# Fewer VectorE instructions in the block inverse of a delta-rule loop

**Profiler page.** One profiled execution on the slowest core, in us unless ns is written; L12 is line 12 of the kernel. 1 busy time (PEld: TensorE's weight loads), 2 busy tenths in 40 slices (PEclk: granted clock), 3 DMA queues, 4 the chain that ended last, 5 costly groups with the idle time before them and its releaser, 6 DMA issues. The chain is left out here.

```text
span 546.3 us, 11169 instructions; the slowest of 8 cores (537.5 to 546.3 us)
## 1 busy us (share of the span) xinstructions
PE 471.9 (86%) x3849; PEld 344.7 (63%) x3849; DVE 413.4 (76%) x1201; ACT 318.1 (58%) x951; POOL 115.8 (21%) x128
## 2 busy tenths in 40 slices
PE   3857899988775999998897999977799999998897
PEld 1536676885541566686675777955684567777765
DVE  3875796786699578888876985957999688986631
ACT  0422894765971458776646973637833568685521
POOL 3000204450210013432320013812100122224210
PEclk9989899999987799999998999999899999999999
DMA  7884879000010300000000000000201200000000
GB/s 173 196 173 94 238 262 303 19 2 0 16 39 9 70 0 1 2 20 2 2 1 0 2 3 0 1 2 5 49 0 55 43 1 2 2 1 3 0 1 19
DMA packets 29911, 24.77 MB, mean 45 GB/s; under 512 B 17632, under 2 KB 28064, under 8 KB 29088
## 3 DMA queue, kind: packets, MB, share of 16 engines
q1 hardware_dynamic: 27232, 21.98, 15.5%
q10 hardware_dynamic: 2624, 2.08, 1.4%
HBM read 20.53 MB, written 2.82 MB: 43 GB/s over the span
## 5 line engine op out<-in xcount | busy, mean ns | idle before, releaser
L551 POOL TENSOR_TENSOR rounded_work<-gate_up,rounded_work 128x512 fp32r<-128x512 f32 x18 | 23.1, 1286 | 85.5 <-ACT rounded_work L536 85.4
L1364 POOL TENSOR_TENSOR work<-work,neg_half 128x4 f32<-128x4 f32 x16 | 16.5, 1031 | 111.1 <-DVE work L2148 111.1
L2047 DVE TENSOR_TENSOR work<-work 128x110 f32<-128x110 f32 (+20 forms) x236 | 38.4, 238 | 0.1
L1382 PE MATMUL bank<-work,qkv_w 128*128 128x256 f32 x96 | 28.1, 443 | 11.4 <-DVE work L1896 11.4
L348 PE MATMUL bank<-ident 128*128 128x512 bf16 x144 | 35.3, 380 | 0.0
L1469 PE MATMUL bank<-g_w,work 128*128 128x512 f32 x56 | 28.5, 647 | 4.9 <-DVE work L2047 4.9
L268 PE MATMUL bank<-lut_one_hot,lut_diag 128*32 128x344 bf16 (+1 forms) x648 | 24.8, 305 | 8.9 <-DVE lut_one_hot L293 5.9
L1382 PEld LDWEIGHTS bank<-work,qkv_w 128*128 128x128 f32 x96 | 20.4, 220 | 18.2 <-DVE work L1896 14.4
L1896 DVE SCALAR_TENSOR_TENSOR work<-bank,conv_w,work 128x253 f32<-128x253 f32 (+2 forms) x72 | 29.2, 472 | 3.0 <-ACT work L1701 3.0
L1600 PE MATMUL bank<-o_w,work 128*128 128x256 f32 x128 | 30.5, 381 | 0.8 <-ACT work L1830 0.8
L1896 DVE SCALAR_TENSOR_TENSOR work<-psum_scores,conv_w,work 128x253 f32<-128x253 f32 (+2 forms) x72 | 29.1, 472 | 2.5 <-ACT work L1701 2.4
(11 more groups left out here) (292 smaller groups left out, 1280.4 us busy)
## 6 DMA issues: line engine op xcount, KB each, us to landing
qkv_w<-in_qkv_wT SPq DMA_DIRECT2D x1, 3072.0 KB, 22.6
gate_up<-in_gate_up SPq DMA_DIRECT2D x1, 2304.0 KB, 13.4
lut_index_bf<-scratch_index SPq DMA_DIRECT2D x12, 172.0 KB, 5.4
g_w<-in_g_wT SPq DMA_DIRECT2D x1, 2048.0 KB, 25.8
o_w<-in_o_wT SPq DMA_DIRECT2D x1, 2048.0 KB, 14.9
lut_index_bf<-scratch_index SPq DMA_DIRECT2D x12, 128.0 KB, 3.7
down<-in_down SPq DMA_DIRECT2D x1, 1152.0 KB, 17.1
work<-scratch_kk SPq DMA_DIRECT2D x8, 128.0 KB, 2.7
```

Source lines behind the costliest of these rows:

```text
L551: pool.tensor_tensor(self.up_lo[n % RING], self.up_source(n), self.up_hi[n % RING].bitcast(F32), ALU.subtract).then_inc(self.up_lo_ready, 1)
L1382: mm = pe.matmul(banks[2 + s % 2][:, i * SEQ:(i + 1) * SEQ], C["qkv_w"][:, k, tile * P:(tile + 1) * P], w["xnT"][:, k, :], start=(k == 0), ...
L2047: dve.tensor_tensor(out, a, b, op).then_inc(inv_part[part], 1)
```

**Old kernel.**

| | before |
|---|---|
| median of 2 runs | 549.92 us (545.23 and 554.62) |
| the profiled execution: time | 548.05 us |
| its span on the slowest core | 546.3 us |
| TensorE busy | 471.9 us, 86% |
| VectorE busy | 413.4 us, 76% |
| ScalarE busy | 318.1 us, 58% |
| GpSimd busy | 115.8 us, 21% |

**Computes.**

```python
def step(Sstate, inp):
    q_t, k_t, v_t, a_t, b_t = inp
    Sstate = Sstate * a_t[..., None, None]
    v_pred = jnp.einsum('bhk,bhkv->bhv', k_t, Sstate)
    delta = (v_t - v_pred) * b_t[..., None]
    Sstate = Sstate + jnp.einsum('bhk,bhv->bhkv', k_t, delta)
    o_t = jnp.einsum('bhk,bhkv->bhv', q_t, Sstate)
    return (Sstate, o_t)
...
_, o = jax.lax.scan(step, S0, (tfirst(q), tfirst(k), tfirst(v), tfirst(alpha), tfirst(beta)))
```

**Patch.**

`transpose_u32` leaves out the last of the four 32x32 quarters. Only quarters 0 and 2 (in `join32`) and the lower half (in `join64`) of `t_inv` are read. `blocks64` on VectorE copies only the first of the two joined blocks to `t_inv`. Both products of `join32` are written to columns 0 to 31 of their rows, so that one copy over all 128 partitions replaces two copies over 32. Counts of semaphores follow.

```diff
+LOWER_QUARTERS = (0, 2, 1)
 PAIRS32 = [(slice(SUB * q, SUB * (q + 1)), slice(SUB * (q + 1), SUB * (q + 2))) for q in range(0, QB, 2)]
...
-                pe.wait_ge(w_ready, 3 * f)
+                pe.wait_ge(w_ready, 2 * f)
...
-            pe.wait_ge(t32_ready, QB * (f + 1))
+            pe.wait_ge(t32_ready, len(LOWER_QUARTERS) * (f + 1))
             for r in range(DREP):
                 for left, right in PAIRS32:
-                    mm = pe.matmul(bank4(banks[0])[right, r, left], bT[left, r, right], t_inv[f % 2][left, r, left],
+                    mm = pe.matmul(bank4(banks[0])[right, r, 0:SUB], bT[left, r, right], t_inv[f % 2][left, r, left],
                                    start=True, stop=True, skip_group_check=True)
...
-            pe.wait_ge(w_ready, 3 * f + 2)
+            pe.wait_ge(w_ready, 2 * f + 1)
             for r in range(DREP):
                 for left, right in PAIRS32:
-                    mm = pe.matmul(bank4(banks[1])[right, r, left], u[right, r, right], wt[right, r, left],
+                    mm = pe.matmul(bank4(banks[1])[right, r, left], u[right, r, right], wt[right, r, 0:SUB],
                                    start=True, stop=True, skip_group_check=True)
...
-            pe.wait_ge(t64_ready, 2 * (f + 1))
+            pe.wait_ge(t64_ready, f + 1)
...
-            pe.wait_ge(w_ready, 3 * f + 3)
+            pe.wait_ge(w_ready, 2 * f + 2)
...
-            for q in range(QB):
+            for q in LOWER_QUARTERS:
                 block = slice(SUB * q, SUB * q + SUB)
                 dve.transpose(t_inv[f % 2][block, :, block], u[block, :, block]).then_inc(t32_ready, 1)
...
-            for left, right in PAIRS32:
-                copy_rows(right, left)
+            copy_rows(slice(0, P), slice(0, SUB))
...
-            for left, right in PAIRS32:
-                dve.tensor_copy(t_inv[f % 2][right, :, left], bank4(banks[1])[right, :, left]).then_inc(t64_ready, 1)
+            left, right = PAIRS32[0]
+            dve.tensor_copy(t_inv[f % 2][right, :, left], bank4(banks[1])[right, :, left]).then_inc(t64_ready, 1)
```

**Forecast.** VectorE and TensorE, both near full, hold each other up in the delta loop. Of 14.1 us removed from VectorE, 7 us was put on the path: 548 - 7 = 541 us, stated as 541.5 us, between 535 and 548.5 us.

**Outcome.** The kernel now needs 1.1% less time.

The kernel after took 541.85 us (median of 11 runs), the kernel before 548.33 us (median of 10). The ratio is 0.9886, with a 95% interval of 0.9859 to 0.9913, so 1.1% faster, or 4.8 to 7.7 us of 548.33 us. Executions in which one die ran at a lower clock are left out of the ratio.

A forecast was written before the change was run, and what follows sets the result against it.

The forecast's parts named there:

- a shared copy over 128 partitions: After the 32-wide join: the one copy left covers 128 partitions in place of 32, and was taken to last as long.
- 14.1 us less VectorE work in all: Delta loop: three VectorE instructions fewer per unit (302, 290 and 291 ns), over sixteen units.
- The discount: Of the VectorE time removed per unit, only 0.3 to 0.6 us lies on the path: 5 to 10 us, 7 us likely.
- the 0.88 us a unit: VectorE time removed from each delta-loop unit: one transpose, one copy after the 32-wide join, one after the blocks of 64.
- the two copies were on the path and the transpose was not: Last units of the second loop: copies in the chain with 0.30 and 0.15 us, the transpose not in it.
- both engines to be near full: Second sequence's loop, 75 us: VectorE waits only 4.3 us for TensorE's 32-wide join, TensorE 3.4 us for VectorE's copy.
- a shorter VectorE gives only what TensorE waits for it: Units whose chain runs through TensorE's projection (1.92 us): gain limited to part of TensorE's 3.4 us of waits in that loop.

**Why the prediction was right, and where it was not.**

**The main cause.** The kernel is faster because VectorE has three instructions of about 0.3 us fewer in each unit of the delta loop, and its list is part of what sets the length of most units. Marks inside the traces (the first `delta` product of each unit) show where. The two delta loops of a core, from the first unit's `delta` product to the last unit's, went from 156.79 to 152.23 us, alike on all 8 cores, and the stretches from the first join to each loop gave 0.28 us more. Each part helps by itself: with the fourth transpose alone left out the loops are 2.33 us shorter, with the shared columns and copy alone 1.99 us, with the second block's copy alone left out 1.82 us.

**The terms.** The forecast put a shared copy over 128 partitions at the length of one over 32: it took 290 ns, as they did. It had 14.1 us less VectorE work in all: the page shows 13.1 us less.

**The discount.** The forecast gave 0.3 to 0.6 us of the 0.88 us a unit to the path, 5 to 10 us in all and 7 us likely. The marks show 4.84 us in 16 units, 0.30 us each, so this term was sized too large and lies at the lower end of its range. The ratio of whole executions makes it 6.25 us, with 4.8 to 7.7 us in the interval. The 541.5 us forecast (its own sum gives 541 us) and the 541.85 us measured are thus closer than the term behind them, and that is luck. What is left between the two figures is the stretch ahead of the first join, which varies from 183 to 191 us among cores. Of the change it holds only the first unit's transposes, after which VectorE stood idle for 4 us before the first join's copy. Those single profiles can't say whether some of the rest belongs to the change.

**The step that failed.** The forecast read from the chain that the two copies were on the path and the transpose was not. The chain is one path through one core's late units. With the transpose alone left out, the loops gave most, 2.33 us. In the third unit of the second sequence VectorE worked without a wait from the copies of the 32-wide join up to what the next `delta` product needs. There the transpose alone gave 0.33 us, and the shared copy alone made the unit 0.18 us longer: VectorE's four gating multiplies, which come next, began together with a GpSimd multiplication and took 1.91 us in place of 1.31 us. The forecast had no such term. It also took both engines to be near full; in the loops TensorE was busy for 143.4 of 156.8 us, VectorE for 129.5 us.

**Where the rest went.** The forecast said that where TensorE's projection is in the chain a shorter VectorE gives only what TensorE waits for it. That was right. In the two loops VectorE worked 10.9 us less, was idle 6.3 us more, and the loops shrank by 4.6 us; TensorE's idle time fell from 13.3 to 9.1 us. VectorE now waits for TensorE's products of the inverse, which come in a fixed order among other products: in the second loop 3.0 us in place of 1.7 us for the last one, and 1.6 us in place of none for the 64-wide join. In the fourth unit of a sequence, where TensorE works without a gap (10.73 us), the change gave 0.01 us or less. The three parts give 6.14 us one by one and 4.56 us together, since in several units they draw on the same gap: in the first unit of the second sequence the transpose alone gave 0.34 us, the shared copy alone 0.39 us, and all three 0.40 us.

Two pairs of runs tell the order of TensorE's work from its amount. With half of the output projection left out, work that stands behind the last product of the inverse, the change was worth 4.39 us in the loops, no more than with all of it. With half of the projection of queries left out, which stands between the 64-wide join and that last product, it was worth 5.63 us, and 0.71 us in place of 0.39 us in the first unit. So what this projection's place costs the change is about 1 us of the 7.8 us that are missing in the loops (14 units at 0.88 us would be 12.3 us). The amount counts where TensorE has no gap: with either cut the fourth unit fell from 10.73 us to 9.86 or 9.87 us, in both kernels, and the change stayed worth nothing there. That the other joins' products hold back the rest by their order is read from the waits and not shown by a run.

**A side effect.** VectorE's gating multiplies took 22.3 us in place of 19.5 us, since they now fall beside a GpSimd multiplication; it is the shared copy that brings them there (22.1 us with it alone). With the GpSimd multiplication cut to a sixteenth of its columns in three of four groups they fell to 18.1 us, and the loops by 0.26 us only. So this took a part of what the shared copy gives alone, and little of what the three give together.

**What to carry to other kernels.**

When two engines hand small products to one another in a fixed order, cutting one engine's list can only win back time for which the other stands idle, unit by unit: here 10.9 us less of VectorE's work took 4.2 us off TensorE's idle time. Look at each unit: a removed instruction pays its full length where its engine runs without a wait up to the next hand-over, and nothing ahead of a wait. Ask too what the instructions behind it will meet when they come earlier. The chain that ended last shows one such path, and is no list of what will pay; gains of parts that draw on one gap don't add.

Where the run-to-run spread is 1%, marks inside the trace can be some 100 times finer: each loop here agrees to 0.07 us on all cores, while the stretch ahead of them varies by 8 us.

**What the runs showed of the hardware.**

A VectorE multiply with two SBUF inputs took 0.34 us alone and up to 1.13 us beside a GpSimd multiplication of 1.05 us. Making VectorE's list shorter moved more of them there.

A VectorE copy from PSUM with 128 elements a partition took 290 ns over 32 partitions and over 128.

In both kernels with half of the output projection left out TensorE's clock fell inside the first loop: in the kernel before the mean granted clock was 0.89 in the third unit on four of eight cores (it has two levels, 1.2 and 2.4 GHz, so a part of the unit ran at the lower one). The unit took 16.0 us there and 14.5 us on the cores that kept full speed. In it TensorE had stood idle for 1.6 us, waiting for GpSimd, on a core of either kind. Such a stretch also stands in the sixth unit, on two cores of the kernel before and on one of the kernel after. In the eight other profiled kernels each loop agrees to 0.07 us on all 8 cores. Each of these kernels was profiled once, and halving the other projection brought no such stretch, so that the cut is its cause is suggested and not shown.
